# Denser mixture slots at the end of a chained four-layer kernel, with two more hidden banks

## What was changed

- Before, chunk 7's 52 parts were spread over 32 slots from slot 253 and chunk 8's went three a slot from slot 285. Now, chunk 7's parts due from slot 256 on go three a slot, and chunk 8 starts in the slot after the last of them, slot 272.
- Hidden sums and projections used from slot 260 on take whichever of five banks was used longest ago: the three hidden banks and the two of the first recurrence. The first use of the latter waits for that recurrence's last readers.
- A group merged in slot 266 or later is projected 6 slots after its merge instead of 3.
- The tables of later stages (taps, summed products, high and low halves) are worked out from the mixture's slots, and move with them.

```diff
--- before.py
+++ after.py
@@ -54,7 +54,7 @@
 SHARED_UNITS = N_SHARED * FF_SHARED // (2 * P)
 UNITS = SHARED_UNITS + N_ROUTED
 USES = 2 * SHARED_UNITS + N_ROUTED
-HID_BANKS = 3
+HID_BANKS, LATE_BANKS, LATE_BANKS_FROM = 3, 2, T + 4
 HIDS, SPLITS = 6, 6
 
 
@@ -147,6 +147,13 @@
         else:
             ahead = [0] * parts
         length = CHUNK_STEPS if c < CHUNKS - 1 else -(-parts // LAST_RATE)
+        if c == CHUNKS - 2:
+
+            even = [MOE_FROM[c] + j * length // parts for j in range(parts)]
+            alone = sum(at < T for at in even)
+            slots += [at if at < T else T + (j - alone) // LAST_RATE for j, at in enumerate(even)]
+            MOE_FROM[CHUNKS - 1] = slots[-1] + 1
+            continue
         slots += [MOE_FROM[c] + (j + a) * length // (parts + ahead[-1]) for j, a in enumerate(ahead)]
     return slots
 
@@ -230,6 +237,18 @@
         order += [(kind, n, i // 2) for kind, n, i in moe_at(g) if kind == "hidden" and i % 2 == 0]
         order += [("post", q, 0) for q, at in enumerate(PROJECT_AT) if at == g]
     return order
+
+
+def bank_turns():
+
+    turns, last = [], {}
+    for i, (kind, n, job) in enumerate(BANK_USES):
+        at = PROJECT_AT[n] if kind == "post" else MOE_SLOTS[MOE.index(("hidden", n, 2 * job))]
+        banks = HID_BANKS + (LATE_BANKS if at >= LATE_BANKS_FROM else 0)
+        b = min(range(banks), key=lambda b: last.get(b, b - banks))
+        turns.append((b, last.get(b)))
+        last[b] = i
+    return turns
 
 
 def tap_slots():
@@ -277,10 +296,11 @@
     SUMMED_AT.append(free_slots(_at, CHAIN_SLOTS, _cost, SUMMED_EVERY[_q], KD * _n))
 MERGE_AT = [max(TAPS_END[q], SUMMED_AT[q][-1] + 3) + 1 for q in range(LAST_GROUP)]
 
-PROJECT_AT = [at + 3 for at in MERGE_AT]
-SLOTS = max(X3_AT[CHUNKS - 1], PROJECT_AT[-1] + 1, TAPS_END[-1], SUMMED_AT[-1][-1] + KD) + 1
+PROJECT_AT = [at + (3 if at < CHAIN_SLOTS else 6) for at in MERGE_AT]
+SLOTS = max(X3_AT[CHUNKS - 1], PROJECT_AT[-1] + 6, TAPS_END[-1], SUMMED_AT[-1][-1] + KD) + 1
 
 BANK_USES = bank_uses()
+BANK_TURNS = bank_turns()
 FOLDS_FROM = 70
 FOLD_AT = [g for g in free_slots(FOLDS_FROM, CHAIN_SLOTS, 300, 1, T - FOLDS_FROM) if all(g not in slots for slots in SUMMED_AT)][:FOLDED]
 
@@ -424,11 +444,11 @@
         ps_rnn_wide, ps_spike_wide = [view(b, WARM_TOK + RNN_TOK // 2) for b in rnn_bank], view(spike_bank, WARM_TOK + SPIKE_TOK)
         ps_rnn, ps_spike = [w[:, :, WARM_TOK:] for w in ps_rnn_wide], ps_spike_wide[:, :, WARM_TOK:]
         ps_y = view(y_bank, P)
-        ps_hid = [view(b, P) for b in hid_bank]
+        ps_hid = [view(b, P) for b in (*hid_bank, *rnn_bank)]
         rnn_cols, spike_cols = KD * (WARM_TOK + RNN_TOK // 2), KD * (WARM_TOK + SPIKE_TOK)
         h_exact = [b[:, rnn_cols:rnn_cols + H_TURNS * KD * B].rearrange("p (k s b) -> p k s b", k=KD, b=B) for b in rnn_bank]
         ps_logits, ps_cond = spike_bank[:, spike_cols:spike_cols + N_ROUTED], y_bank[:, 0:N_ROUTED]
-        ps_post = [view(b, 2 * P) for b in hid_bank]
+        ps_post = [view(b, 2 * P) for b in (*hid_bank, *rnn_bank)]
         conv_sums = [dve_bank[:, kd * SUM_COLS:(kd + 1) * SUM_COLS] for kd in range(KD)]
         beside = lambda j: dve_bank[:, KD * SUM_COLS + j * N_ROUTED:KD * SUM_COLS + (j + 1) * N_ROUTED]
         u_own = beside(0).rearrange("p (k n) -> p k n", k=KD)
@@ -485,15 +505,18 @@
             return USES * c + (2 * m + job if m < SHARED_UNITS else SHARED_UNITS + m)
 
         def bank_of(n, job=0):
-            return BANK_USES.index(("hidden", n, job)) % HID_BANKS
+            return BANK_TURNS[BANK_USES.index(("hidden", n, job))][0]
 
         def bank_of_post(q):
-            return BANK_USES.index(("post", q, 0)) % HID_BANKS
+            return BANK_TURNS[BANK_USES.index(("post", q, 0))][0]
 
         def wait_bank(engine, use):
 
-            before = use - HID_BANKS
-            if before < 0:
+            bank_, before = BANK_TURNS[use]
+            if before is None:
+                if bank_ >= HID_BANKS:
+                    engine.wait_ge(h_lo_done, T - 1)
+                    engine.wait_ge(x1_done, added_h(T))
                 return
             kind, n, job = BANK_USES[before]
             if kind == "post":
```

## The computation

```python
x = x + rnn(x)       # h = tanh(x_t @ Wx.T + h @ Wh.T), 256 steps
x = x + spike(x)     # u = a*(u - s) + (1-a)*(x_t @ W.T + s @ Vz); s = u > 1, 256 steps
x = x + mixture(x)   # 2 shared experts: (silu(x @ w1.T) * (x @ w3.T)) @ w2.T
                     # 8 routed: gelu(x @ r_w1.T) @ r_w2.T * gate, top 2 by sigmoid scores
x = x + state(x)     # conv over 32 taps, proj = conv @ Wp + bp, u = x @ Ws + bs,
                     # state = decay*state + dt*softplus(b)*u, y = tanh(c)*state, y @ Wo + bo
```

## Where the time went without the edit

| what | us |
|---|---|
| median of 3 runs (367.7 to 370.08) | 368.37 |
| the profiled execution | 368.52 |
| its span, slowest core | 366.7 |
| TensorE busy | 339.9 |
| VectorE busy | 289.3 |
| ScalarE busy | 257.1 |
| GpSimd busy | 206.4 |

### Its profile

One profiled execution on the slowest core, in us unless ns is written; L12 is line 12 of the kernel. 1 busy time (PEld: TensorE's weight loads), 2 busy tenths in 40 slices (PEclk: granted clock), 3 DMA queues, 4 the chain that ended last, 5 costly groups with the idle time before them and its releaser, 6 DMA issues.

```text
span 366.7 us, 22372 instructions; the slowest of 8 cores (364.4 to 366.7 us)
## 1 busy us (share of the span) xinstructions
PE 339.9 (93%) x8902; PEld 327.3 (89%) x8902; DVE 289.3 (79%) x1667; ACT 257.1 (70%) x1227; POOL 206.4 (56%) x401
## 2 busy tenths in 40 slices
PE   3699999899999999999999999999999999889894
PEld 2588898899999999999999999999999998879783
DVE  3887899487457799875667798987988989989874
ACT  4465888577766677765577788886978786777814
POOL 2745458313631267338834587577656756797752
PEclk9999999999999999999999999999999999999986
DMA  7867434001000100020001000010002000110003
GB/s 191 236 199 194 156 92 112 8 6 60 5 4 4 62 4 5 4 61 5 4 4 62 4 4 5 14 51 5 2 5 63 4 6 2 60 31 4 3 2 115
DMA packets 7560, 17.07 MB, mean 47 GB/s; under 512 B 1824, under 2 KB 4000, under 8 KB 7456
## 3 DMA queue, kind: packets, MB, share of 16 engines
q1 hardware_dynamic: 7376, 15.64, 14.9%
q10 hardware_dynamic: 80, 0.00, 0.0%
HBM read 14.55 MB, written 1.08 MB: 43 GB/s over the span
## 4 chain that ended last, share of the span: by engine, by line
PE 77%; DVE 8%; issue 5%; ACT 5%; POOL 3%; DMA 1%; POOLq 0%; ACTq 0%; DVEq 0%
PE rnn_bank L592 22%; PE hid_bank L592 22%; PE spike_bank L592 15%; PE y_bank L592 15%; PE hid_bank L704 2%; DVE hid_lo L1157 1%; POOL hid L1278 1%; ACT h_split L836 1%; DMA small<-small_w 1%; DVE w_split L1128 1%; DVE h_split L1060 1%; DVE dve_bank L1037 1%; DVE u_mem L1079 1%; POOL tap_sum L1289 0%; ACT hid L870 0%
## 5 line engine op out<-in xcount | busy, mean ns | idle before, releaser
L592 PE MATMUL rnn_bank<-h_split,wh_split 128*128 128x40 f16 (+1 forms) x3060 | 125.1, 179 | 9.0 <-ACT h_split L836 3.1
L592 PE MATMUL hid_bank<-stream_split,w_split 128*128 128x128 f16 (+1 forms) x1728 | 119.1, 213 | 1.9 <-DVE act_g L1137 1.3
L592 PEld LDWEIGHTS rnn_bank<-h_split,wh_split 128*128 128x128 f16 x3060 | 106.7, 97 | 15.7 <-ACT h_split L836 4.5
L592 PEld LDWEIGHTS hid_bank<-stream_split,w_split 128*128 128x128 f16 x1728 | 91.9, 98 | 2.5 <-DVE act_g L1137 1.6
L592 PE MATMUL spike_bank<-spikes,v_split 128*128 128x40 f16 (+1 forms) x2040 | 91.2, 179 | 1.8 <-issue 0.8
L836 ACT ACTIVATE h_split<-rnn_bank 128x8 f16<-128x8 f32 x255 | 45.1, 177 | 66.0 <-PE rnn_bank L592 63.6
L592 PE MATMUL y_bank<-hid_hi,w_split 128*128 128x128 f16 (+1 forms) x864 | 89.8, 213 | 1.2 <-DVE hid_lo L1157 0.9
L1278 POOL TENSOR_TENSOR hid<-hid,gates_all 128x256 f32<-128x256 f32 (+1 forms) x72 | 57.8, 804 | 42.7 <-ACT hid L870 26.2
L1289 POOL TENSOR_TENSOR tap_sum<-tap_sum,tap_product 128x128 f32<-128x128 f32 (+3 forms) x114 | 65.5, 585 | 22.6 <-ACT tap_product L893 22.4
L592 PE MATMUL y_bank<-hid_lo,w_split 128*128 128x128 f16 (+1 forms) x432 | 74.0, 213 | 0.0
L1037 DVE SCALAR_TENSOR_TENSOR dve_bank<-stream,small,dve_bank 128x128 f32<-128x128 f32 (+3 forms) x212 | 73.5, 388 | 0.0
(11 more groups left out here) (143 smaller groups left out, 469.7 us busy)
## 6 DMA issues: line engine op xcount, KB each, us to landing
rows<-big_w SPq DMA_DIRECT2D x14, 512.0 KB, 4.2
gates_all<-gates_scratch SPq DMA_DIRECT2D x7, 512.0 KB, 4.2
small<-small_w SPq DMA_DIRECT2D x1, 772.0 KB, 8.2
stream<-x_t SPq DMA_DIRECT2D x2, 256.0 KB, 4.1
gates_all<-gates_scratch SPq DMA_DIRECT2D x2, 256.0 KB, 4.0
out_t<-stream SPq DMA_DIRECT2D x2, 256.0 KB, 3.1
small<-small_w SPq DMA_DIRECT2D x1, 384.0 KB, 3.4
stream<-x_t SPq DMA_DIRECT2D x1, 384.0 KB, 4.3
```

The source lines that it names most:

```text
L592: last = nc.tensor.matmul(out, w, v, start=first and j == 0, stop=j == len(pairs) - 1, skip_group_check=True)
```

## On the chip

Change in run time: +1.5%.

The changed kernel takes 374.16 us (median of 4 runs, 373.27 to 374.99) against 369.23 us of the kernel before in the same measurement: ratio 1.0146, 95% interval 1.0119 to 1.0172. It is 5 us slower. The profiled execution took 373.27 us; its slowest core spans 371.5 us (366.7 before).

A forecast was written before the change was run, and what follows sets the result against it. VectorE was taken as the bound of the last 67 us: its gaps, estimated at 4.4 us, should close by 2.5 us, so 368.4 - 2.5 = 365.9 us, range 363.0 to 369.2 us.

The forecast's parts named there:

- The parts drawn in: TensorE, slots 256 to 265: 15 parts, 5.0 us, into 1.06 us free; spikes' chain ends about 4 us later.
- Work taken from behind it, so no loss in itself: TensorE, slots 256 to 265: the drawn-in parts are only moved forward, so the chain's 4 us delay costs nothing.
- VectorE as the bound: Last 55 us: VectorE's work stays, its gaps are an estimated 4.4 us, and somewhat over half, 2.5 us, should close.
- The fold waits for group 4's projection, and no longer for chunk 8: TensorE's folded matmuls, 7.87 us: chunk 8 done 13 slots sooner; they wait for group 4's projection, 3 slots further back.
- The way to the slower side: Before the fold: tap sums pushed back, group 4 merged late, TensorE idle, fold 3 us later, 371.5 us; slower chance 0.11.

The follow-up runs named there:

- The run with the whole loss removed: Changed kernel without gate waits of chunks 7 and 8, last 8 of group 4's 22 products and sums 4 columns wide: 369.36 us, ratio 1.0001.

## Looking back

### Why the prediction was wrong

**The outcome and its main cause.** A gain of 2.5 us to 365.9 us was forecast; the kernel became 5 us slower (374.16 against 369.23 us). Packing the mixture's parts closer on TensorE made GpSimd late with the tap sums and the merge of group 4. GpSimd works in order, was busy 5.00 of 5.00 us at 320 to 325 and at 325 to 330 us in the kernel before, and alternates with ScalarE, which makes the products for its sums. On that merge hang both TensorE's fold (44 matmuls with folded weights, for the last group's taps) and VectorE's scan. The merge moved from 337.53 to 344.19 us, and the scan from 351.31 to 355.75 us. With the slots undone and the new banks and later projections kept, the time was that of the kernel before (ratio 1.0003). With the dense slots kept, but GpSimd's waits for the gates of chunks 7 and 8 taken away and 8 of group 4's 22 products and sums made 4 columns wide, it was that of the kernel before as well (1.0001), while the same edits gave the kernel before nothing (1.0004). These edits relieve ScalarE and GpSimd together; which of the two has to be relieved was not told apart.

**The parts drawn in: right in kind, miscounted, with a smaller delay.** 15 parts, 5.0 us of TensorE work, were to come into slots 256 to 265, with 1.06 us free, and the spikes' chain was to end about 4 us later. By the tables in the two kernels that say which slot a part is in, these slots hold 30 parts where they held 17: 13 more, at 0.335 us each 4.4 us. The last spike step's sums were read at 314.76 us instead of 312.22, 2.5 us later.

**"Work taken from behind it, so no loss in itself": this step failed.** It holds for TensorE's work alone. The gatings of the drawn-in parts came ahead of tap sums that stayed where they were: already the merge of group 3 started 6.8 us later (325.97 against 319.17 us), with eight gatings of chunk 7 ahead of it instead of three. The router of chunk 8 sits in slot 269 and did not move forward with its chunk, so its sums came 4.5 us later and its gates 7.7 us later, while they were wanted 3 us sooner. GpSimd stood still for 2.67 us in front of chunk 8's first gating, with group 4's sums behind it in its queue; with that wait alone gone the time was 372.13 us, 1.7 us less by the ratios (intervals overlapping a little), and with chunk 7's wait of 2.59 us gone too 371.80 us, 2.7 us less by the ratios and clear of noise. The Trainium skill's page "DMA: Bandwidth & Descriptors", section "Anatomy of one DMA — SWDGE (gpsimd) path", puts a fixed cost of about 2.0 us on each transfer that GpSimd issues, plus the bytes at 436 GB/s. Here SyncE issues the two transfers that bring the gates out and in again: the 2 KB store landed after 1.7 us, near the page's figure, and the 256 KB load after 3.7 us, where its fit gives an estimated 2.6 us; the measurement decides.

**VectorE as the bound: the estimate of its gaps was right, its use was not.** The gaps were put at 4.4 us over 55 us; from 300 us to its last tap at 355.11 us VectorE was busy 50.82 of 55.11 us, so 4.29 us. That is an upper bound of a gain, and was turned into a gain by taking half of it. After the change the same work took 51.68 us of 59.57, gaps of 7.89 us: instead of closing by 2.5 us, they grew by 3.6 us, about the wait of 3.55 us in front of the scan. The row that should have stopped this was in the profile before: GpSimd busy 5.00 of 5.00 us at 325 to 330 us. An engine that is full, runs in order and holds both the gatings (pulled forward) and the tap sums (not pulled forward) has a queue that gets longer ahead of everything behind it; five more gatings came to stand ahead of the merge, and GpSimd had 2.38 us more to do there.

**The fold waits for group 4's projection, and no longer for chunk 8: right.** It began after a wait of 1.55 us for ScalarE's copy of that projection. The further delay of the projection (6 slots behind the merge instead of 3) cost nothing that can be measured: it was kept in the run with the slots undone, at ratio 1.0003.

**The way to the slower side: right in mechanism, too small in size, and too low in chance.** It said: tap sums pushed back, group 4 merged late, TensorE idle, the fold 3 us later, 371.5 us, so 3.1 us of the 4.9 us that were measured. The fold was 3.18 us later. Missing were two things: that it then also ran longer, 9.86 us instead of 7.87, and that VectorE's scan hangs on the same merge. After 1.97 us of work in 340 to 345 us TensorE's granted clock was 0.50, 1.2 GHz. The Trainium skill's page "TensorE: Matmul & The Clock Gate", section "Part 1: The HAM clock gate (the "warmup" mystery)", calls the low clock the default, which activity releases; the trace agrees, with 1.00 back at 355 us once the fold had been running. Yet keeping the clock up for the fold alone was worth nothing: with TensorE kept busy by useless matmuls the fold took 7.39 us and the kernel still 374.12 us, as the scan's road was as late (it waited 2.48 us for GpSimd) and the clock was 0.50 for the outputs instead. What the low clock costs by itself is open. The chance given to "slower by over 1%" was 0.11.

### What to carry to other kernels

Before work is packed closer on the busiest engine, ask for each in-order engine what the packing puts ahead of its next deadline, and whether all inputs of the work pulled forward (here a router and a load of its gates) are pulled forward too. Count the idle time of an engine as a bound, not as a gain, and price the road that the change makes the last one on its own. When two roads of about equal length hang on one late event, curing one of them (here the slow fold) shows nothing; take the lateness itself away. Compare stages over all cores and not on the slowest one alone: the first gate wait seemed to be worth 2.05 us of the merge there and was worth 1.0 us by the median.

### What the runs showed that was not expected

- Keeping TensorE busy in its gaps moved its slow stretch instead of removing it: the clock was 1.00 until 355 us and 0.50 at 360 to 365 us, and the first outputs took 2.07 us for 8 matmuls (1.16 us in the changed kernel, 1.36 us in the kernel before). The run with the whole loss removed had 0.50 at 360 to 365 us as well, and took 369.36 us.
- The time of group 4's merge is not a measure of the kernel's: put 2.1 us forward at the cost of the last gating (median of the cores) it gave nothing (375.35 us against 374.16, intervals overlapping), while 1.0 us by a wait removed went with 1.7 to 2.0 us less. In the run with the whole loss removed it was still 3.2 us later than in the kernel before. The start of the scan, counted from VectorE's last taps of group 3, was the better measure: 47.8 us before, 52.1 changed, 54.2 with the merge put forward, 48.0 with the loss removed.
- Taking GpSimd's second wait of the same size away (chunk 7's, 2.59 us) moved the merge only 0.4 us further: GpSimd waited 8.8 us for ScalarE in all from 300 to 348 us, 6.7 us in the changed kernel.
